# Expert stage of a vision tower: second GELU written into PSUM, scatters released by quarter, result homes given back after the tile before

## The diff under test

The full GELU writes its result over the products in their PSUM bank instead of into `full`, which is gone; the subtraction reads it there, and TensorE waits for the subtraction (`low_done`) before it overwrites the bank. VectorE signals each of the first three quarters of a combine (`quartered`) and the last one (`combined`) in every tile, not the last tile alone, and GpSimd waits for each quarter before it scatters it. After the second scatter of a tile, GpSimd waits until all scatters of the tile before have landed and gives that tile's home back; before, it did this after the fourth scatter for the tile two before.

```diff
-        full = [*(in_patches(TILE, "p (c s) -> p (c s)", c=1) for c in range(FC - 1)), raw[:, 0]]
...
-                    wait(pe, gelu_done, k * FC + (c + 1 - FC))
+                    wait(pe, low_done, k * FC + (c + 1 - FC))
...
-                    act.activation(hidden[:, 0, c, :], ps_g[c][:], ACT.Gelu).then_inc(high_done, 1)
-                    act.activation(full[c], ps_g[c][:], ACT.Gelu).then_inc(gelu_done, 1)
+                    act.activation(hidden[:, 0, c, :], ps_g[c], ACT.Gelu).then_inc(high_done, 1)
+                    act.activation(ps_g[c], ps_g[c], ACT.Gelu).then_inc(gelu_done, 1)
...
-                    if isinstance(k, int) and k == NT - 1:
-                        one.then_inc(last_parts, 1)
-                    elif j == TJ - 1:
+                    if j == TJ - 1:
                         one.then_inc(combined, 1)
+                    else:
+                        one.then_inc(quartered, 1)
...
-                dve.tensor_tensor(hidden[:, 1, c, :], full[c], hidden[:, 0, c, :].bitcast(F32), ALU.subtract).then_inc(low_done, 1)
+                dve.tensor_tensor(hidden[:, 1, c, :], ps_g[c], hidden[:, 0, c, :].bitcast(F32), ALU.subtract).then_inc(low_done, 1)
...
             def store_tile(k, v, g):
                 fixed = isinstance(k, int)
-                last = fixed and k == NT - 1
                 pool.wait_ge(placei_ready, k + 1)
-                if not last:
-                    pool.wait_ge(combined, k + 1)
-                pool.sem_inc(pool_passed, 1)
                 for j in range(TJ):
-                    if last:
-                        pool.wait_ge(last_parts, j + 1)
+                    if j == TJ - 1:
+                        pool.wait_ge(combined, k + 1)
+                    else:
+                        pool.wait_ge(quartered, k * (TJ - 1) + (j + 1))
+                    pool.sem_inc(pool_passed, 1)
                     pool.indirect_dma_start(
                         out=out, out_offset=bass.IndirectOffsetOnAxis(ap=place_i[:, v, j:j + 1], axis=0),
                         in_=res[:, v, j, :], in_offset=None,
                         bounds_check=NTOK - 1, oob_is_err=False).then_inc(stored[v], 16)
-                if not (fixed and k < 2):
-
-                    pool.wait_ge(stored[(v - 2) % V], (g if v < 2 else g + 1) * (16 * TJ))
-                    pool.sem_inc(results_left, 1)
+                    if j == 1 and not (fixed and k == 0):
+
+                        pool.wait_ge(stored[(v - 1) % V], (g if v < 1 else g + 1) * (16 * TJ))
+                        pool.sem_inc(results_left, 1)
```

More of the change, by code:

```diff
@@ L288, in build @@
         stored = [sem(f"stored{v}") for v in range(V)]
-        results_left, last_parts = sem("results_left"), sem("last_parts")
+        results_left, quartered = sem("results_left"), sem("quartered")
         block = ctx.enter_context(nc.Block())
```

## The computation

```python
xn = _layernorm(expert_in, gamma)
hidden = jax.nn.gelu(jnp.einsum('ebcd,edh->ebch', xn, w1), approximate=False)
expert_out = jnp.einsum('ebch,ehd->ebcd', hidden, w2)
out = jnp.einsum('ebcd,bnec->bnd', expert_out, combine)
...
h = h + _L0_ffn_ref(_layernorm(h, axis=-1), ...)
```

## Baseline

| what | before |
|---|---|
| time, median of 3 (lowest, highest) | 836.68 us (836.42, 842.56) |
| the profiled execution: its time, its span | 837.63 us, 835.8 us |
| mean granted clock of TensorE | 0.987 |
| busy over the span: PE, DVE, ACT, POOL | 812.0, 676.1, 466.5, 639.5 us |
| busy from 600 to 640 us (40.00 us): PE, DVE, ACT, POOL | 40.00, 32.59, 32.40, 31.47 us |
| DMA share from 600 to 640 us | 0.81 |
| L1578 scatter of 128 rows, x208: busy, mean of one | 247.7 us, 1191 ns |
| L896 full GELU, 128x512, to SBUF, in the stretch 520 to 800 us | 592 to 619 ns |
| L895 rounded GELU, 128x512, the same stretch | 598 to 606 ns |

### Profiler output for the unedited kernel

The page is one execution under the profiler, slowest core; times in us unless marked ns, Lnnn a source line. Parts: engine busy times, 40 slices in busy tenths (PEclk is TensorE's granted clock), DMA queues, the critical chain, the costliest instruction groups (busy, mean ns, idle before and its releaser), DMA issues.

```text
span 835.8 us, 21484 instructions
## 1 busy us (share of the span) xinstructions
PE 812.0 (97%) x6076; PEld 754.7 (90%) x6076; DVE 676.1 (81%) x2995; ACT 466.5 (56%) x1044; POOL 639.5 (77%) x762
## 2 busy tenths in 40 slices
PE   8999999999999999999999789999999999999995
PEld 7999999999999999999999667878888888888884
DVE  6688888888888788878888878888878887888884
ACT  3433443344344443344335267877788878887783
POOL 1367888788878877887878778878777877878786
PEclk9999999999999999999999889999999999999998
DMA  9545446445544455445540554778787877878771
GB/s 262 180 165 176 144 167 208 152 143 183 185 156 168 150 186 176 154 147 184 190 146 26 161 123 132 231 239 300 235 303 259 295 261 270 286 264 294 234 284 50
DMA packets 74076, 164.38 MB, mean 197 GB/s; under 512 B 11138, under 2 KB 49819, under 8 KB 60962
## 3 DMA queue, kind: packets, MB, share of 16 engines
q1 hardware_dynamic: 59918, 136.85, 48.0%
q0 software_dynamic: 12960, 26.26, 9.9%
q10 hardware_dynamic: 1140, 0.65, 0.3%
HBM read 77.92 MB, written 28.84 MB: 128 GB/s over the span
## 4 chain that ended last, share of the span: by engine, by line
PE 90%; POOL 3%; DVE 2%; issue 2%; DMA 1%; SPq 1%; ACT 0%; POOLq 0%; DVEq 0%; ACTq 0%
PE ps_h L542 21%; PE ps_oo L565 6%; PE ps_bu L626 5%; PE ps_oo L568 5%; PE ps_oo L567 5%; PE ps_h L543 5%; PE ps_oo L681 4%; PE ps_oo L678 4%; PE ps_oo L679 4%; PE ps_bu L631 3%; PE ps_ut L601 3%; PE ps_rank L710 2%; PE ps_h L701 2%; PE ps_bu L679 2%; PE ps_bu L681 2%; PE ps_bu L678 2%
## 5 line engine op out<-in xcount | busy, mean ns | idle before, releaser
L1578 POOL DMA_INDIRECT out<-xm,place_i x208 | 247.7, 1191 | 63.6 <-issue 51.7
L1413 POOL DMA_INDIRECT lists<-rows,dest x197 | 198.0, 1005 | 54.8 <-issue 47.2
L820 ACT ACTIVATE u_b<-h_b,nmr,rs 128x128 f32<-128x128 f32 x197 | 81.3, 483 | 247.3 <-DVE nmr L1094 247.3
L542 PE MATMUL ps_h<-wm,xm 128*128 128x128 f32 x1568 | 207.5, 275 | 1.6 <-DMA xm<-x_main 1.5
L542 PEld LDWEIGHTS ps_h<-wm,xm 128*128 128x128 f32 x1568 | 191.1, 192 | 2.1 <-DMA xm<-x_main 1.7
L1371 DVE TENSOR_TENSOR hidden<-xm,hidden 128x512 fp32r<-128x512 f32 x156 | 103.7, 692 | 59.5 <-ACT xm L896 59.5
L1397 POOL TENSOR_TENSOR rows<-ve,half_t 128x8 f32<-128x8 f32 (+1 forms) x50 | 82.3, 1646 | 4.2
L543 PE MATMUL ps_h<-wt,xt 85*128 85x128 f32 x392 | 75.8, 274 | 0.0
L681 PE MATMUL ps_oo<-hidden,w_t 128*128 128x512 f32 x176 | 70.3, 399 | 1.2 <-DVE hidden L1371 1.2
L678 PE MATMUL ps_oo<-hidden,w_t 128*128 128x512 f32 x176 | 70.0, 398 | 0.0
L679 PE MATMUL ps_oo<-hidden,w_t 128*128 128x512 f32 x176 | 69.4, 394 | 0.0
(11 more groups left out here) (285 smaller groups left out, 2201.1 us busy)
## 6 DMA issues: line engine op xcount, KB each, us to landing
w_t<-w_all SPq DMA_DIRECT2D x55, 1024.0 KB, 4.9
xm<-x_main SPq DMA_DIRECT2D x47, 1024.0 KB
xm<-lists SPq DMA_DIRECT2D x44, 264.0 KB, 5.7
xt<-x_tail SPq DMA_DIRECT2D x49, 160.0 KB
out<-xm,place_i POOLq DMA_INDIRECT x208
lists<-rows,dest POOLq DMA_INDIRECT x197, 4.2
raw<-w SPq DMA_DIRECT2D x12, 256.0 KB, 5.5
xm<-lists SPq DMA_DIRECT2D x16, 132.0 KB
```

What stands on the lines that cost most here:

```text
L542: pe.matmul(ps_h[:, rows_t], xm[:, XSLOT[q], c, rows_t], wm[:, c, :], start=(c == 0), stop=False)
L820: last = act.activation(u_b[:, t, :], h_b[:, XSLOT[slot(q, 1)], t, :], ACT.Identity, bias=nmr1[:, t:t + 1], scale=rs1[:, t:t + 1])
L1413: pool.indirect_dma_start(out=lists, out_offset=bass.IndirectOffsetOnAxis(ap=dest[:, qs, t:t + 1], axis=0), in_=rows[:, qs, t, R_H:R_H + L ...
L1578: pool.indirect_dma_start(out=out, out_offset=bass.IndirectOffsetOnAxis(ap=place_i[:, v, j:j + 1], axis=0), in_=res[:, v, j, :], in_offset ...
```

## Measured

The edit cost 0.8% of the run time.

The changed kernel takes 845.26 us (median of 8 runs, 844.21 to 846.93) against 837.55 us (median of 8) of the kernel before: ratio 1.008, 95% interval [1.006, 1.010]. It is slower by 7.7 us, outside the predicted range. The profiled execution has a span of 842.9 us, 7.1 us more than before.

What follows compares the result with a forecast made beforehand. The prediction took TensorE to bound stage two, one tile about every 6.46 us. Its terms, -0.8 (homes), -0.3 (quarter release) and +0.6 (landing wait), summed to -0.5 us: 836.2 us, between 832.5 and 843.0.

Steps and rivals of the forecast that it cites:

- TensorE bounds stage two, and its later wait is free: Stage two: TensorE busy 40.00 of every 40 us; waiting for the subtraction instead of the GELU costs nothing.
- The GELU in PSUM gives nothing: GELU and subtraction in stage two: an output and an operand move to PSUM, nothing credited to VectorE or ScalarE.
- The homes given back sooner save VectorE's one wait for a home (a result buffer), 0.8 us: Between tiles 2 and 3, while GpSimd plans the halves: VectorE's wait for a home goes, about -0.8 us.
- The quarter release saves 0.28 us at the end: Last two tiles' scatters on GpSimd: the first started after 0.58 us idle where 0.30 is the rule; saves 0.28 us.
- The wait for the tile before costs 0.3 us in each of the last two tiles, and nothing else: After the second scatter, GpSimd waits until the tile before has landed: perhaps +0.3 us in each of the last two tiles.
- the rival below: Landing wait in every tile under heavy DMA: GpSimd slowest by 0.3 us a tile, 850 us; slower by over 1%: 0.14.
- the 5.96 us of the estimate: GpSimd's scatters, in the slower case: 1.19 us each and 0.30 idle, 5.96 us of a tile's 6.46.

## Review

### Why the prediction was wrong

The main cause of the 7.7 us: after the second scatter of every tile, GpSimd now waits until the whole tile before has landed. Each tile has four scatters, 1.28 us apart, so the last scatter of the tile before is only two scatters (2.6 us) back, and beside the weight loads that is too short: the idle time before the third scatters adds up to 76.3 us, against 15.9 us before. The wait keeps GpSimd from working off the backlog that it has from the start of stage two, and the backlog is paid at the end: the last scatter began 7.1 us later than before, though the last combine began 2.4 us sooner. With only the wait put back to its old place and distance (after the fourth scatter, for the tile two before), the kernel took 834.72 us; with the wait moved behind the fourth scatter, still for the tile just before, 834.88 us; with the new wait as the only change to the kernel before, 857.24 us.

The prediction was 836.2 us, a little faster than before. Its steps:

- *"TensorE bounds stage two, and its later wait is free."* Right for TensorE: it was busy 40.00 of each 40 us from 560 to 800 us in both kernels. But it went on that other engines count only where TensorE waits for them, and the 7.7 us came without any such wait: GpSimd ends the kernel, and what it is behind counts in full.
- *"The GELU in PSUM gives nothing."* Right for VectorE (686 ns against 689) and ScalarE (597 ns against 592 to 619); wrong for GpSimd, which was not looked at. The subtraction with both operands in SBUF had lengthened the scatters: 1191 ns, against 977 ns with the operand in PSUM. As the only change this is worth little (836.19 us, ratio 0.9985 [0.9969, 1.0001]), but GpSimd then enters tile 3 with a backlog of 15.3 us instead of 25.6. That is most likely why the whole change costs 7.7 us and the new wait alone 19.9 (857.24 against 837.32 of the kernel before, timed beside it); no run has the new wait and the GELU in PSUM without the quarter release.
- *"The homes given back sooner save VectorE's one wait for a home (a result buffer), 0.8 us."* Right that it goes; no such wait is in the changed kernel's trace. But the GELU in PSUM alone, with the old wait, removed it too. From the combine of tile 2 to the last one, the changed kernel took 315.97 us and the one before 316.50, so it was worth 0.5 us at most.
- *"The quarter release saves 0.28 us at the end."* Right in direction; the size is open. It was read from GpSimd's gap in the kernel before. Of two kernels with the GELU in PSUM and the old wait that differ only in the quarter release, the one with it began its last tile's scatters 1.5 us after the combine had begun, and the one without 2.0 us. They took 834.72 and 836.19 us, which is not clear of the noise.
- *"The wait for the tile before costs 0.3 us in each of the last two tiles, and nothing else."* This is the step that failed. In the last two tiles the wait cost nothing: the third scatter began 0.30 us after the end of the second, as before. It cost its time in the tiles ahead of them, 58 us of idle time that the sum put at nothing; only the rival below priced it. The landing time was taken from the quiet end of the span, as 2.4 us after the end of a scatter, that is 3.3 us after its start; with the up to 0.9 us that it gave a new issue, and 2.6 us covered, its own terms allow up to 0.7 us and not 0.3. In truth the four scatters of tile 48, when the weight loads were over, landed 2.3 us after their start. A third scatter can follow without a stall 3.8 us after the start of the last scatter of the tile before. It began about 1.0 us after that landing where it had to wait for it, in the seven tiles where both are in the trace, so a landing may take some 2.8 us. Beside the weight loads, with the DMA engines 0.79 busy, a tile's last scatter took 3.4 to 4.7 us in these seven cases, and from tile 20 to 44 GpSimd sat idle 1.67 us in the mean before the third scatter, where 0.30 is the rule.
- *"It ends slower, at 850 us, if the same wait stalls GpSimd in every tile and makes it the slowest engine by 0.3 us a tile."* The right wait, the wrong way from it to the time. GpSimd ran at TensorE's pace: it started 149 scatters from 560 to 800 us, one tile in 6.44 us. Two things were left out. The scatters became shorter, so four of them took 5.1 us with their idle time and not the 5.96 us of the estimate, and the stall of some 1.4 us a tile filled the rest. And GpSimd enters tile 3 with a backlog (25.6 us before, 17.9 after) and has to be faster than TensorE to lose it. The kernel before lost 23.6 us of it by tile 50, the changed one 6.2. That the time of 845.26 us lies near the 850 us of this rival is in part luck, since no engine was slower than TensorE by 0.3 us a tile.

Why the backlog stops between 13 and 16 us and does not go on shrinking: the landings are long because of the weight loads. With those loads cut to a quarter through most of the stage, and the new wait kept, the scatters landed after 2.2 us instead of 3.5, the backlog was gone by tile 26, and the kernel took 834.84 us. The loads come at TensorE's pace, at least one a tile, so a wait that ends when they let a scatter through repeats at that pace. The changed kernel's trace agrees: from tile 20 to 44 each third scatter began 0.2 to 2.8 us after the issue of a weight load. This last step is argued from the equal periods, not shown by itself.

### What to carry to other kernels

Before moving a wait for a landing, measure the landing in the stretch where the wait will stand, under its own DMA traffic and from the start of the transfer's instruction, and count what is issued between the transfer and the wait; here four scatters covered it and two did not. An engine that is off the critical path but trails it needs room to catch up: compare its distance from its producer at the start and the end of the stage, because idle time that only holds a backlog in place is paid at the end. And a buffer count that already suffices (six homes, one wait of 0.8 us) gives no reason to return buffers sooner.

### What the runs showed of the hardware

A scatter issued from GpSimd took 1191 ns while VectorE's subtraction read both operands from SBUF, and 977 to 978 ns when one of them came from PSUM, whatever ScalarE did with its own output. In the first case the length goes with the overlap: 1327 ns in the mean for the scatters that overlapped such a subtraction, 985 ns for the others. The small planning instructions of GpSimd shrank with it, from 13 us to between 9.4 and 9.6 us in all. The Trainium skill, SBUF — State Buffer, section "Who interferes with whom", says that a VectorE instruction with at most one SBUF input, outside the modes that use two ports, does not contend with GpSimd, while one with two contends with a GpSimd instruction that reads SBUF; the 978 and the 1191 ns agree with it, if the scatter reads its row numbers (`place_i`) from SBUF while it is busy. The same section infers that descriptor generation needs the write interface, which such an instruction leaves free. The runs do not tell whether it is the reading of the row numbers or the making of the descriptors that is slowed.

The landing of a scatter of 64 KB depends on what else is under way: 3.5 us in the median beside weight loads of 1 MB (16 landings), 2.2 us beside loads that were mostly of 256 KB (20 landings). The Trainium skill, DMA: Bandwidth & Descriptors, section "Queues, rings and completion order", says that each DMA engine takes turns between its queues, a packet at a time. The two medians agree with a scatter that shares the engines with the loads.
